# Bias rows on another queue, paced gate copies and four operations moved in a fused attention and mixture-of-experts layer

## The diff under test

- The two bias rows are loaded by the queue of SyncE (SP), right behind the first x and ahead of the table of constants, instead of by ACT's queue behind two weights.
- `WARM` goes from (8, 6, 3, 4, 4, 3) to (8, 1, 3, 4, 3); the places read entries 0 to 4, so the place behind `turn_rows` runs 1 product instead of 6, and the last place 3 instead of 4.
- Of a unit's 8 gate copies, the first two are issued at once, and each later one when the `scale_x` of the expert two before it is done.
- The layer norm's shift (minus mean times 1/deviation) is computed by POOL in two operations instead of by DVE in one.
- The residual and moments of sequence 1's third tile go from turn 14 to turn 15.
- On TensorE, `turn_x1(1)` goes from behind `down(1)` to between `up(3)` and `down(2)`.

```diff
-        WARM = (8, 6, 3, 4, 4, 3)
+        WARM = (8, 1, 3, 4, 3)
...
             sp.dma_start(xt_sb[:, 0, :], x_t[0]).then_inc(xt_in[0], 16)
+            sp.dma_start(rows_in_sb[:, C:C + KVS], b_kvs).then_inc(rows_in, 16)
+            sp.dma_start(rows_in_sb[:, 0:C], bq.rearrange("c o -> o c")).then_inc(rows_in, 16)
             sp.dma_start(table[:, 0:n_early], consts[:, 0:n_early]).then_inc(table_in, 16)
...
                 for e in range(EXPERTS):
+                    wait(sp, xe_ready, EXPERTS * u + e - 1 if e > 1 else 0)
                     sp.dma_start(gate_b[u][:, e, :], gate_dram[u, e].partition_broadcast(P)).then_inc(gate_in[u][e], 16)
...
                 pool.tensor_tensor(var[:, sets], mv[:, sets, :, 1], eps[:], ALU.add).then_inc(added, 1)
+                if sets == 0:
+                    pool.tensor_scalar(less_mean[:], mv[:, 0, :, 0], -1.0, None, ALU.mult).then_inc(less_ready, 1)
                 pool.wait_ge(added, u + 1)
                 pool.tensor_tensor(rstd[:, sets], var[:, sets], minus_half[:], ALU.pow).then_inc(ready, 1)
+
+            def shift1(u):
+
+                pool.wait_ge(rstd_ready, u + 1)
+                pool.wait_ge(less_ready, u + 1)
+                pool.tensor_tensor(shift[:], less_mean[:], rstd[:, 0], ALU.mult).then_inc(shift_ready, 1)
...
                 if i == 11:
                     inverse_deviation(0, 0, mv_ready, UT, var_done, rstd_ready)
+                    shift1(0)
...
                 if n == 3:
                     inverse_deviation(1, 0, mv_ready, UT, var_done, rstd_ready)
+                    shift1(1)
...
                 if 2 <= n + 1 < N_UP:
                     up(n + 1)
+                if n == 2:
+                    turn_x1(1)
                 if n:
                     down(n)
-                if n == 1:
-                    turn_x1(1)
...
             act.dma_start(wkvs_sb[:, C:KVS], w_kvs[:, C:KVS]).then_inc(wkvs_in, 16)
-            act.dma_start(rows_in_sb[:, C:C + KVS], b_kvs).then_inc(rows_in, 16)
-            act.dma_start(rows_in_sb[:, 0:C], bq.rearrange("c o -> o c")).then_inc(rows_in, 16)
             act.dma_start(wq_in_sb[:], wq_t).then_inc(wq_in, 16)
...
-            def shift1(u):
-                dve.wait_ge(rstd_ready, u + 1)
-                wait(dve, x1_ready, u)
-                dve.scalar_tensor_tensor(shift[:], mv[:, 0, :, 0], -1.0, rstd[:, 0], ALU.mult, ALU.mult).then_inc(shift_ready, 1)
...
-                if i == 11:
-                    shift1(0)
...
-                if 3 <= i <= TURNS and turn_of(i - 3)[1] % 2 == 1:
+                if 3 <= i <= TURNS and i != 14 and turn_of(i - 3)[1] % 2 == 1:
                     residual(turn_of(i - 3)[0], turn_of(i - 3)[1] // 2)
                     tile_moments(turn_of(i - 3)[0], turn_of(i - 3)[1] // 2)
+                if i == 15:
+                    residual(1, TILES - 2)
+                    tile_moments(1, TILES - 2)
...
-                if n == 1:
-                    shift1(1)
```

More of the change, by code:

```diff
@@ L183, in post_ln_layer @@
         var = sb("var", [P, 2, UT])
+        less_mean = sb("less_mean", [P, UT])
         rstd = sb("rstd", [P, 2, UT])
@@ L270, in post_ln_layer @@
         weighted, res_ready, w_lo_ready = sem("weighted"), sem("res_ready"), sem("w_lo_ready")
-        var_done, rstd_ready = sem("var_done"), sem("rstd_ready")
+        var_done, rstd_ready, less_ready = sem("var_done"), sem("rstd_ready"), sem("less_ready")
         var2_done, rstd2_ready, xe_ready = sem("var2_done"), sem("rstd2_ready"), sem("xe_ready")
```

## What the kernel has to compute

```
x: (16, 512, 128) float32; 16 heads of 8; 64 keys kept for each query; 8 experts, top 2, and one shared
key_scores = x @ Wks + bks
top_k_idx  = top_k(where(causal, key_scores, -inf), 64)     # the same keys for all heads
out  = softmax(q . k[top_k_idx] / sqrt(8)) . v[top_k_idx]
x1   = layernorm(x + out @ Wo.T + bo)
gate = top 2 of softmax(x1 @ gate_w.T)
for each expert e:  xe = x1 * gate_e;  y += (silu(xe @ w1[e]) * (xe @ w3[e])) @ w2[e]
y   += the shared expert, with gate 1
out  = layernorm(x1 + y)
```

## Where the time went without the edit

| what | value |
|---|---|
| time, median of 3 runs (lowest, highest) | 152.71 us (151.53, 154.12) |
| the profiled execution: its own time, its span | 153.06 us, 151.3 us |
| spans of the eight cores | 143.5 to 151.3 us |
| TensorE busy | 128.2 us (85%) |
| DVE, POOL, ACT busy | 103.7, 89.5, 66.4 us |
| chain that ended last: PE, DVE, issue, POOL, ACT, DMA | 49%, 21%, 11%, 7%, 6%, 3% |
| POOL, a 128x4 addition (L451), mean | 290 ns |
| gate_b copy, 256 KB, median from issue to landing | 6.8 us |

### Its profile

How to read it: one execution, slowest core, us unless ns; L and a number is a source line. 1 busy time by engine, 2 the same in 40 slices (tenths; PEclk the granted TensorE clock), 3 DMA queues, 4 the chain that set the end, 5 groups by cost and what they waited for, 6 DMA issues and landing times.

```text
span 151.3 us, 4856 instructions; the slowest of 8 cores (143.5 to 151.3 us)
## 1 busy us (share of the span) xinstructions
PE 128.2 (85%) x1977; PEld 94.1 (62%) x1977; DVE 103.7 (69%) x259; ACT 66.4 (44%) x141; POOL 89.5 (59%) x106
## 2 busy tenths in 40 slices
PE   6398999989999999978996995949989978899900
PEld 2134455757776777656875784739869866787800
DVE  6152998888999889858778234854647297797352
ACT  2213354434445666567324162197645361644100
POOL 8920759767996698985993336675260546660030
PEclk9999999999999999999997589995999999999985
DMA  4700263672111123120000179000005940002002
GB/s 89 206 0 0 53 125 75 151 126 65 55 26 42 52 56 66 54 56 4 4 4 4 50 204 293 12 4 0 0 4 47 343 170 0 2 2 74 0 0 69
DMA packets 12874, 9.79 MB, mean 65 GB/s; under 512 B 6562, under 2 KB 10404, under 8 KB 12852
## 3 DMA queue, kind: packets, MB, share of 16 engines
q1 hardware_dynamic: 12416, 9.28, 24.0%
q10 hardware_dynamic: 436, 0.20, 0.6%
HBM read 7.77 MB, written 0.56 MB: 55 GB/s over the span
## 4 chain that ended last, share of the span: by engine, by line
PE 49%; DVE 21%; issue 11%; POOL 7%; ACT 6%; DMA 3%; ACTq 1%; POOLq 1%; DVEq 0%
PE bank_b L518 15%; PE bank_o L518 12%; PE bank_kv L518 11%; PE bank_a L518 5%; DVE q_hl L1096 4%; POOL xe L469 3%; DMA rows_in_sb<-in_bq 3%; DVE qbd_bf L1102 3%; PE bank_kv L554 2%; DVE xn_sb L1052 2%; ACT x L847 2%; DVE rowmax L1002 2%; PE bank_m L518 2%; POOL q_hl L474 2%; DVE rden L1008 1%
## 5 line engine op out<-in xcount | busy, mean ns | idle before, releaser
L433 POOL TENSOR_TENSOR maxmask<-rowmax,mask 128x512 bf16<-128x512 f32 x28 | 28.7, 1045 | 11.6 <-issue 7.8
L469 POOL TENSOR_TENSOR xe<-xt_sb,gate_b 128x512 f32<-128x512 f32 x16 | 20.3, 1279 | 17.4 <-DMA gate_b<-gate_dram 11.6
L840 ACT ACTIVATE probs<-bank_b 128x512 f32<-128x512 f32 x32 | 17.5, 597 | 14.4 <-PE bank_b L518 14.4
L518 PEld LDWEIGHTS bank_kv<-w_sb,qbd_bf 128*128 128x128 f32 x144 | 19.4, 199 | 5.9 <-DVE qbd_bf L1102 2.6
L518 PE MATMUL bank_kv<-w_sb,qbd_bf 128*128 128x128 f32 x144 | 20.3, 285 | 3.1 <-issue 1.9
L1002 DVE TENSOR_REDUCE rowmax<-bank_a 128x4 f32<-128x512 f32 x32 | 20.5, 681 | 1.1 <-PE bank_a L518 1.0
L518 PE MATMUL bank_b<-qbd_hl,kt_hi 32*128 32x256 f32 x128 | 16.7, 338 | 0.8 <-issue 0.4
L1096 DVE TENSOR_TENSOR q_hl<-xe,q_hl 128x512 fp32r<-128x512 f32 x14 | 12.9, 920 | 4.4 <-ACT q_hl L880 4.4
L880 ACT ACTIVATE q_hl<-xe 128x512 fp32r<-128x512 f32 x16 | 10.1, 629 | 11.9 <-POOL xe L469 10.6
L518 PEld LDWEIGHTS bank_b<-qbd_hl,kt_hi 32*128 32x128 f32 x128 | 10.0, 190 | 5.7 <-issue 2.6
L518 PE MATMUL bank_a<-q_hl,w_hi 128*128 128x512 f32 x36 | 12.0, 414 | 1.0 <-DVE q_hl L1096 1.0
(11 more groups left out here) (139 smaller groups left out, 296.3 us busy)
## 6 DMA issues: line engine op xcount, KB each, us to landing
gate_b<-gate_dram SPq DMA_DIRECT2D x16, 256.0 KB, 6.8
gate_b<-in_w SPq DMA_DIRECT2D x6, 192.0 KB, 3.2
qbd_hl<-q_hl SPq DMA_DIRECT2D x8, 112.0 KB, 2.2
w_sb<-in_w SPq DMA_DIRECT2D x3, 192.0 KB, 2.6
xt_sb<-in_x_t SPq DMA_DIRECT2D x2, 256.0 KB, 5.4
xn_sb<-in_x SPq DMA_DIRECT2D x2, 256.0 KB, 4.5
out_y<-xn_sb SPq DMA_DIRECT2D x4, 128.0 KB, 1.9
table<-in_consts SPq DMA_DIRECT2D x1, 386.0 KB, 5.9
```

The lines of the kernel that those rows point to most:

```text
L433: pool.tensor_tensor(maxmask[:, i % 2, g], rowmax[:, i % 2, g].unsqueeze(2).to_broadcast([P, PAIRS, P]), mask_of(s, k).unsqueeze(1).to_bro ...
L469: pool.tensor_tensor(x_of(n), x1t[:, u, :], gate_b[u][:, ORDER[e], :], ALU.mult).then_inc(xe_ready, 1)
L518: return pe.matmul(out_, lhs, rhs, start=start, stop=stop, skip_group_check=True)
L840: act.activation(probs[:, i % 2, PER_BANK * g:PER_BANK * (g + 1)].rearrange("p h q -> p (h q)"), bank_b[g][:], ACT.Exp, scale=SCALE).then_ ...
```

## Forecast, written ahead of the run

The prediction took the kernel as bound by TensorE and other engines' short round trips between its stages. Terms 2.0 + 0.5 + 0.5 + 1.0 + 0.8 = 4.8 us, taken as 4.2, gave 148.5 us (145.8 to 151.6).

## On the chip

The kernel now needs 4.7% less time.

| | before | after |
|---|---|---|
| time, median (lowest, highest) | 152.78 us (151.53, 154.12), 4 runs | 145.70 us (144.56, 147.79), 4 runs |
| ratio, 95% interval | | 0.9528 (0.9456 to 0.9600) |
| the profiled execution: its own time, its span | 153.06, 151.3 us | 145.0, 142.9 us |
| spans of cores 0 to 7 | 144.5 150.8 144.7 150.6 145.6 151.3 143.5 148.3 | 140.4 138.6 142.9 140.8 139.4 141.5 141.3 138.8 |

The change takes 4.7% off, 7.1 us.

What follows compares the result with a forecast made beforehand.

Steps and rivals of the forecast that it cites:

- the head: Start of the kernel: bias row issued earlier and fewer products of zeros, net 2.0 us saved.
- the pacing of the gate copies: Expert phase: unit 1's first gate copies land about 2 us sooner, removing the 0.81 us wait of `up(10)`; counted as 0.8 us.
- The bias row's earlier arrival: Start of the kernel: as SP's third transfer instead of ACT's fourth, the row leaves about 0.5 us earlier.
- The five products of zeros: Start of the kernel, behind the bias row: five fewer products of 0.46 us each save 2.3 us, before the clock's give-back.
- The low clock: Projections at the start: with fewer products of zeros the clock rises later in the work, giving back 0.8 us.
- The moves in turns 11 and 14 and of the turning: Shift 0.5 us, residual and moments 0.5 us, and turning of x1 in the expert phase about 1.0 us, all saved.
- The residual's move: Turn 14: residual and moments (0.21 and about 0.5 us) no longer stand before the reciprocal, saving 0.5 us.
- The shift's move: Turn 11: 1.01 us leaves DVE's chain, POOL gains two operations of about 0.3 us; net 0.5 us saved.
- the turning of x1: Expert phase: `up(3)` placed ahead of the turning fills about 1.0 us of TensorE's 2.09 us idle time.
- The fear of pacing: Expert phase: copies over 4 us even alone delay unit 1's experts about 0.3 us each; with a late clock, 154.5 us.

## Afterwards

### Why the prediction was right in direction and too small in size

The prediction was 148.5 us (145.8 to 151.6); measured were 145.7 us, 7.1 us off the time instead of 4.2, just outside the range. The outcome has two main causes of equal size: the head (bias rows on another queue, fewer products of zeros), which alone gave 3.1 us (ratio 0.9796), and the pacing of the gate copies, which alone gave 3.1 us (0.9798). Together they gave 6.2 us (0.9597), and the three moved operations about 1 us more, less than those intervals resolve.

- **Pacing, predicted 0.8 us, measured 2.2 (on top of the rest) to 3.1 (alone). This is the step that failed.** The prediction priced eight copies at once by one wait, 0.81 us ahead of `up(10)` on the slowest core. What such a burst of 2 MB really did was to make one core of each pair of neighbours the longer one by 4 to 6 us. Before, the odd cores' spans were 148.3 to 151.3 us and the even ones' 143.5 to 145.6; the expert phase from `up(0)` to `up(17)` (`up(n)` is the first product of expert step n) took 52.6 us on average on the odd and 47.4 on the even. With the pacing taken out of the changed kernel (147.1 us) one core of each pair is 3.9 to 5.7 us longer again. Of this difference of 5.2 us, 1.7 lies between `up(9)` and `up(12)`, where the second unit's burst lands; most of the rest lies at the first unit's, a stretch to which the prediction gave no cost. On core 3 of the kernel before TensorE stood 4.33 us in it, held by no semaphore, until 1.3 us after a packet of its instructions had come, and then ran at 1.2 GHz. The spans of all eight cores stood in the profile, and the difference between neighbours could have been read there.
- **The head, predicted 2.0 us, measured 3.1 (1.3 to 4.9; in the traces the second sequence's projection starts 3.0 us sooner).** The bias row's earlier arrival was put at 0.5 us, the time by which it is issued sooner. It can be read 2.86 us sooner, because behind the first x it took 2.5 us from issue to use and behind two weights 4.7 (2.27 to 6.94 us). With the queue alone moved, the second sequence's projection started 2.2 us sooner, and the copy behind the row ended one of GpSimd's fills earlier (6.74 instead of 8.48 us). The five products of zeros gave 0.8 us net instead of 1.5. The low clock took back more than the 0.8 us allowed: the first sequence's query projection took 1.9 us on all eight cores with the head changed alone, and 1.0 to 1.9 before. That accounts for 0.6 us on average; where the rest went was not followed.
- **The moves in turns 11 and 14 and of the turning, predicted 2.0 us, measured about 1 with pacing and 1.9 without it.** The size came out partly by luck. The residual's move gave 0.7 us (predicted 0.5): the reciprocal follows the gates by 0.11 instead of 0.85 us. The shift's move gave 0.7 us on five cores of the kernel after and nothing on the other three, the slowest among them (predicted 0.5). On undisturbed cores the turning of x1 gained nothing (predicted 1.0): without pacing in either kernel, `up(2)` to `up(3)` took 3.2 instead of 3.8 to 4.7 us, but `up(3)` to `up(4)` 3.7 instead of 3.2 and `up(5)` to `up(6)` 3.8 instead of 3.0. The prediction also left out what a wait costs when the clock falls behind it. Behind the wait for the reciprocal the last turn ran at 1.2 GHz on five of the 40 cores profiled without the moves, and `up(0)` came 2.6 us later for it; on none of the 24 with them. Behind the wait for x1, `up(3)` to `up(4)` took 4.4 to 4.8 instead of 3.2 us on six of the 40. No run moved one of the three operations alone.
- **The fear of pacing, a copy of over 4 us that holds up each expert, was half right.** A paced copy lands in 3.2 to 3.9 us (medians by core), and GpSimd waits 17 to 21 us for copies instead of 7 to 13. But the shorter core of each pair lost nothing by it (139.7 us on average with and without pacing in the changed kernel), and the longer one gained 2.3 us (144.3 to 142.0).

What stays open: whether two neighbouring cores share what the copies use (no run gave one core of a pair a burst and its neighbour none), why the later one loses so much more than the earlier, and why TensorE's instructions come late even with few copies under way: with six of the first unit's copies held back until behind the stop, it still stood 1.75 to 2.29 us on four cores. The Trainium skill, DMA: Bandwidth & Descriptors, section "Measured (HBM→SBUF, 128 partitions, SWDGE, issued from GpSimd)", says that with both cores of an HBM domain streaming each gets roughly half the domain's bandwidth. That something is shared fits the spans, but they look like one core served ahead of the other, not like halves. By each core's own time axis, the longer core had issued its first gate copy later in 19 of 20 pairs of the five kernels with bursts, and in the twentieth 0.03 us earlier; the axes of two cores are not aligned in the records, so the order is an indication only.

### What to carry to other kernels

Look at the spans of all cores before pricing anything on the slowest: a regular difference between neighbours is a cost of its own, and what makes a core the slowest can lie in a stretch where its chain shows only "issue". A burst of transfers that nobody needs yet is not free: here it came with late copies or late instructions on one core of each pair, and an idle TensorE then often paid again in clock. Two buffers ahead of use, paced by their consumer, cost the shorter core of a pair nothing here and gave the longer one over 2 us. And a reading from the slowest core of each kernel can mislead about a move: the shift gave nothing there and 0.7 us on most other cores.

### What was not expected of the hardware

- TensorE stopped in the middle of a call for 0.9 to 4.3 us with its data ready, at the same instruction on every core that stopped, and twelve instructions later in program order once twelve fewer stood ahead. It went on 1.2 to 1.6 us after the end of a 16 KB packet of instructions, 32 times of 32. Stops of over 2.3 us were seen only where eight gate copies had been issued at once; the packet then started later but took no longer (0.9 to 1.0 us in the longest stops).
- In five profiled kernels with bursts (before, the bias rows' queue alone, the head alone, everything but the pacing, the burst behind the stop), one core was 2.2 to 6.4 us longer than its neighbour in 19 pairs of 20, and 1.8 us in the last. In three with pacing (alone, after, and without the three moves) the differences were 0.7 to 2.6 us. Over all executions that the ratios use, the mean differences are 4.2 to 5.7 us in four kernels with bursts (all but the bias rows' queue alone), and 2.1 to 2.3 us in the three with pacing; single pairs overlap (0.4 to 7.1, and 1.3 to 4.0).
- A VectorE copy of 128 elements of one partition lasted up to 4.24 us, always until one of GpSimd's fills was over (it ended at 6.74 or 8.49 us, fills at 6.67 and 8.41).
